# A decoder layer on one core: the order of the routed experts, and what becomes of those without tokens

## The chip, the cores and the metric

The kernel runs on one core of one Trainium2 chip. The metric is the device time of one execution in microseconds (us), as the median over several runs. TensorE is called PE here, its weight loads PEld, VectorE DVE, ScalarE ACT, GpSimd POOL and SyncE SP; SP issues most DMAs.

## What is computed

A post-norm decoder layer over 4 sequences of 512 tokens (2048 tokens, width 512): self-attention, then a quantised cross part, then a mixture of experts, each followed by a residual and a layer norm. The change touches only the third part:

```python
scores = sigmoid(xf @ gate_w.T)                    # 2048 tokens x 16 experts
sg = (scores + expert_bias).reshape(T, 4, 4)       # four groups of four experts
gidx = top_k(sg.max(axis=-1), 2)                   # the two best groups of a token
idx = top_k(where(group chosen, sg, -inf), 4)      # four experts of a token
w = scores[idx] / sum(scores[idx])
h = silu(xf @ w1[e]) * (xf @ w3[e])                # w1, w3: 512 x 352 for each expert
y = sum over the four experts of w * (h @ w2[e])   # w2: 352 x 512
z = silu(xf @ sw1) * (xf @ sw3) @ sw2              # shared part, as two experts of 352
out = layernorm(x + y + z)
```

How many tokens an expert gets is known only when the router has run, on the chip.

## The kernel before

**Stages.** Attention and the quantised part run sequence by sequence. The shared part runs over 16 tiles of 128 tokens (n = 0 to 15), each with two halves s = 0 and 1, the two shared experts; tiles 0 to 7 lie among the last sequence's quantised part, tiles 8 to 15 run alone. Between the halves of these tiles (`between`) DVE does the work of routing in slices: `totals` at (8, 1), `places` at (9, 0), `slots` at (9, 1), then one-hot tables up to tile 14, and `owners`, `firsts` and `sources` at the end. Each small operation of a slice waits for the one ahead of it (`link`). DVE runs a slice ahead of its own part of that half, the product `hg` that PE transposes next (`turned`), so PE can come to wait for a long slice.

**Routed tiles.** The pairs of a token and an expert are laid out by expert, each expert padded to whole tiles of 128 rows: `ntile` is the number of tiles of each expert (before: at least one), `base` and `tend` where its tiles begin and end, and all tiles together make up to 80. `tiles` writes out one body for each: the first 63 always run, then bodies in groups of two, each behind a flag: group g runs where 63 + 2g is at most the number of tiles. A body j multiplies tile j with w1 and w3 (`up`), transposes the next gathered tile, and does the last product of tile j-1 (`down_routed`), so that one body more than there are tiles is always run. POOL gathers the rows of tile j+3 and adds those of tile j-1 to the result in memory by an indirect DMA, one after the other.

**Weights.** The weights of an expert go from memory into one of two raw buffers (`room`); ACT and DVE then split each into a high and a low part (`split`: three copies of ACT, three subtractions of DVE), into one of two buffers of `w_s`. The split of an expert is done in the first tile of the expert ahead of it: `first_i` marks these bodies, `need_i` gives the number to wait for and `buf_i` the buffer. The numbers count the two shared experts first, so that routed expert e is number e + 2. SP's queue loads the weights by `expert(e, par)`: it waits until the split of number e has emptied the raw buffer (`s_wlo`, `s_w2lo`), and until all loads ahead have landed (`s_wup`, `s_wdown`). Experts 0 and 1 are loaded at tiles 2 and 3 of the shared part, the others in a loop that comes behind it.

Of the kernel before, what the change touches and what calls it, by code (L numbers as in the profile page):

```python
# [8 lines left out]
I32 = mybir.dt.int32  # L9
# [5 lines left out]
P = 128  # L15
# [19 lines left out]
def decoder_layer(nc, x, fside, ctxw, Wqkv, bqkv, Wo, bo, gate_w, ebias, w1, w2, w3, sw1, sw2, sw3, out):  # L35
# [20 lines left out]
    with ExitStack() as ctx:  # L56
# [403 lines left out]
        first_f = se("first_f", [P, RT])  # L460

# [18 lines left out]
        s_slotT = sem("s_slotT")  # L480
        s_oha = sem("s_oha")
# [8 lines left out]
        NLOW, NPLACE = 31, 37  # L490
# [54 lines left out]

        MUST = TOPK * T // P
# [69 lines left out]
        def _(sp):  # L616
# [3 lines left out]
            def expert(e, par):  # L620

                sp.wait_ge(s_wlo, 2 * (e + 1))
                apart(sp)
                sp.wait_ge(s_wup, 32 * (e + SH))
                apart(sp)
                weights(sp, s_wup, [(w1_r[:, par], w1_v[:, bass.ds(e, 1)]), (w3_r[:, par], w3_v[:, bass.ds(e, 1)])])
                sp.wait_ge(s_w2lo, e + 1)
                apart(sp)
                sp.wait_ge(s_wdown, 32 * (e + SH))
                apart(sp)  # L630
                weights(sp, s_wdown, [(w2_r[:, par, 0:NKF - 1, :], w2[bass.ds(e, 1), 0:W2K, :].rearrange("e (k p) d -> p (e k) d", p=P)),
                             (w2_r[0:F - W2K, par, NKF - 1, :], w2[bass.ds(e, 1), W2K:F, :].rearrange("e p d -> p (e d)"))])
# [13 lines left out]
            def half(kind, n, s, par):  # L646
# [6 lines left out]
                if isinstance(n, int) and 2 <= n < 4:  # L653
                    expert(n - 2, par)
# [85 lines left out]
            with sp.Fori(1, E // 2) as e2:  # L740
                for par in range(2):
                    expert(2 * e2 + par, par)
# [6 lines left out]
            for g in range(NT // FG):  # L749
                rows = slice(FG * g, FG * (g + 1))  # L750
                sp.wait_ge(s_cy, FG * (g + 1))
                sp.dma_start(o_v[:, rows], fin[:, rows, :]).then_inc(s_out, 16)
            sp.wait_ge(s_out, 16 * (NT // FG))
# [561 lines left out]
        def _(dve):  # L1315
# [23 lines left out]

            def places():  # L1340
# [5 lines left out]
                link(dve.tensor_scalar(ntile[:, :], ntile[:, :], 1.0, None, ALU.max))  # L1346
                pe2 = wa[:, 0:E * E].rearrange("p (e k) -> p e k", e=E)
                link(dve.tensor_tensor(pe2, ntile[:, :].rearrange("p (o e) -> p o e", o=1).to_broadcast([P, E, E]),
                                       tri16[:, :, :], ALU.mult))
# [49 lines left out]
            def firsts():  # L1399

                link(dve.tensor_scalar(need_f[:, :], need_f[:, :], float(E - 1), float(SH + 1), ALU.min, ALU.add))
# [3 lines left out]
                link(dve.scalar_tensor_tensor(out=first_f[:, :], in0=need_f[:, :], scalar=float(E + SH), in1=first_f[:, :],  # L1405
# [7 lines left out]
                link(dve.tensor_tensor(run_f[:, 0:NG], jrow[:, GSTART:RT:GROUP, 0], tend[:, E - 1:E].to_broadcast([P, NG]),  # L1413
# [400 lines left out]
```

## Time and profile before

| what | us |
|---|---|
| median of 3 runs | 1440.59 |
| lowest and highest of them | 1435.06, 1440.94 |
| the profiled execution, its own time | 1438.92 |
| span of its trace | 1437.2 |

The span is the stretch from the first to the last instruction in the trace; 1.7 us of the execution lie around it. All times of rows are microseconds from the start of the span, and lengths of single instructions are in us in a list in order of time, in ns in the groups. A row of PE gives a run of matmuls of one line; what stands in brackets is how long the engine was idle ahead of it, and what released it. The granted clock of PE is given as a share of its full 2.4 GHz; 0.50 is the lower level of 1.2 GHz.

### The profile page before, as it was taken

What the parts mean: (1) busy time and instruction counts of PE and PEld (TensorE: products, weight loads), DVE (VectorE), ACT (ScalarE), POOL (GpSimd) and SP (SyncE); (2) the same over time, 40 slices, a digit from 0 to 9 for tenths busy, and PEclk for the clock granted to TensorE, in tenths of its full rate; (3) what the DMA queues carried; (4) which work ended last, traced back from release to release, by engine and by line L of the source; (5) the groups of instructions that cost most, each with busy time, mean ns of one, the idle gap of its engine ahead of it and who ended that gap; (6) DMA issues with size and microseconds to landing.
All of it is one profiled execution on the core that took longest, in us unless ns stands there. A gap on an engine that the chain in (4) does not pass through costs nothing.

```text
span 1437.2 us, 24171 instructions
## 1 busy us (share of the span) xinstructions
PE 1318.4 (92%) x7367; PEld 984.6 (69%) x7375; DVE 868.4 (60%) x1455; ACT 440.0 (31%) x651; POOL 405.1 (28%) x496
## 2 busy tenths in 40 slices
PE   7998899979999899969998998999999999999991
PEld 3554455434554445458888887999999999888891
DVE  2442777578776877697766776334343344766534
ACT  1123144411542144423220003223232233554423
POOL 1022002400150014200101671434443443443542
PEclk9897999999999999989999999999999999999996
DMA  8351335206321433422210010745463465868447
GB/s 287 99 129 45 115 91 147 76 28 177 90 74 58 145 91 89 157 68 90 99 65 30 30 38 31 205 85 133 81 145 76 77 145 137 243 177 270 89 75 257
DMA packets 89664, 163.26 MB, mean 114 GB/s; under 512 B 8544, under 2 KB 29536, under 8 KB 89520
## 3 DMA queue, kind: packets, MB, share of 16 engines
q1 hardware_dynamic: 72640, 121.83, 27.2%
q0 software_dynamic: 16896, 39.86, 14.1%
q8 instruction: 64, 1.05, 0.3%
q14 instruction: 64, 0.52, 0.1%
HBM read 112.64 MB, written 49.02 MB: 112 GB/s over the span
## 4 chain that ended last, share of the span: by engine, by line
PE 67%; DVE 13%; issue 9%; DMA 6%; ACT 3%; POOL 1%; SPq 1%; DVEq 1%; ACTq 0%; POOLq 0%
PE psR L1153 12%; PE psUA L1053 11%; PE psUB L1053 11%; PE psY L1060 8%; PE psR L1060 4%; PE psOT L1274 4%; PE psR L1243 4%; PE psST L1257 3%; DMA sx_d<-yg,dst_i 2%; PE psTX L1036 2%; PE psTH L1069 2%; DMA room<-in_L_ffn_w_dram 2%; PE psR L1167 1%; DVE nm L1652 1%; DVE xs L1568 1%
## 5 line engine op out<-in xcount | busy, mean ns | idle before, releaser
L1053 PE MATMUL psUA<-w_s,xgT 128*128 (+1 forms) x1284 | 237.5, 334 | 10.8 <-DVE xgT L1450 4.1
L1053 PE MATMUL psUB<-w_s,xgT 128*128 (+1 forms) x1284 | 225.1, 324 | 0.0
L1053 PEld LDWEIGHTS psUA<-w_s,xgT 128*128 128x128 f32 x1284 | 208.2, 191 | 17.0 <-issue 7.1
L1053 PEld LDWEIGHTS psUB<-w_s,xgT 128*128 128x128 f32 x1284 | 211.0, 190 | 0.0
L861 POOL DMA_INDIRECT sx_d<-yg,dst_i x74 | 122.1, 1649 | 272.2 <-ACT yg L943 203.7
L905 ACT ACTIVATE silg<-psUA 128x352 f32<-128x352 f32 x107 | 49.6, 464 | 394.5 <-PE psUB L1053 394.5
L1060 PE MATMUL psY<-w_s,hgT 128*128 (+3 forms) x621 | 162.6, 406 | 0.0
L822 POOL TENSOR_SCALAR_AFFINE_SELECT pT<-pT 128x128 f32<-128x128 f32 (+1 forms) x192 | 61.7, 338 | 307.3 <-ACT pT L983 307.1
L1459 DVE SCALAR_TENSOR_TENSOR hg<-silg,cws,psUB 128x352 f32<-128x352 f32 x75 | 43.4, 579 | 170.0 <-ACT silg L905 170.0
L1652 DVE TENSOR_REDUCE nm<-psR 128x1 f32<-128x128 f32 (+3 forms) x256 | 113.3, 485 | 44.6 <-PE psR L1245 40.6
L1060 PEld LDWEIGHTS psY<-w_s,hgT 128*128 128x128 f32 (+1 forms) x621 | 113.8, 191 | 22.0
L1153 PE MATMUL psR<-xT,room 128*128 128x512 f32 x256 | 116.6, 602 | 1.4 <-ACT xT L953 1.4
L1465 DVE CAST hgT<-psTH 128x384 fp32r<-128x384 f32 x107 | 59.5, 556 | 92.5 <-PE psTH L1069 88.5
L848 POOL DMA_INDIRECT xg<-x_d,src_i x78 | 97.7, 1252 | 60.4 <-issue 22.2
L1243 PE MATMUL psR<-kst,qst 96*128 96x256 f32 (+2 forms) x256 | 94.8, 439 | 13.9 <-DMA kst<-scr_d 4.5
L983 ACT ACTIVATE pT<-psST 128x512 f32<-128x512 f32 (+1 forms) x128 | 83.7, 704 | 62.7 <-PE psST L1257 61.6
L1330 DVE TENSOR_TENSOR w_s<-room,w_s (+2 forms) x54 | 88.0, 1666 | 17.6 <-ACT w_s L896 16.2
L1060 PE MATMUL psR<-w_s,hgT 128*128 (+1 forms) x333 | 86.7, 404 | 0.0
L1153 PEld LDWEIGHTS psR<-xT,room 128*128 128x128 f32 x256 | 47.8, 193 | 55.1 <-issue 51.1
L1274 PE MATMUL psOT<-pT,v_s 128*32 128x256 f32 (+3 forms) x512 | 81.2, 446 | 0.1
L1278 PE MATMUL psDEN<-pT,hot 128*32 128x256 f32 (+3 forms) x512 | 81.1, 446 | 0.0
L896 ACT CAST w_s<-room (+2 forms) x54 | 73.5, 1403 | 19.7 <-DVE xr L1667 9.5
(229 smaller groups left out, 1920.6 us busy)
## 6 DMA issues: line engine op xcount, KB each, us to landing
room<-in_L_ffn_w_dram SPq DMA_DIRECT2D x32, 704.0 KB, 6.3
scr_d<-qhl SPq DMA_DIRECT2D x32, 512.0 KB, 3.7
qst<-scr_d SPq DMA_DIRECT2D x48, 256.0 KB, 4.0
kst<-scr_d SPq DMA_DIRECT2D x48, 256.0 KB, 6.1
room<-in_L_ffn_w_dram SPq DMA_DIRECT2D x16, 512.0 KB, 6.0
xt<-in_x_dram SPq DMA_DIRECT2D x4, 1024.0 KB, 7.5
xr<-in_x_dram SPq DMA_DIRECT2D x4, 1024.0 KB, 5.0
breg<-in_fside_BxS2xS_dram SPq DMA_DIRECT2D x4, 1024.0 KB, 8.2
```

The lines of the kernel that those rows point to most:

```text
L848: pool.indirect_dma_start(xg[:, slot, :], None, x2_d, bass.IndirectOffsetOnAxis(ap=src_i[:, j:j + 1], axis=0)).then_inc(s_gat[slot], 16)
L861: pool.indirect_dma_start(sx_d, bass.IndirectOffsetOnAxis(ap=dst_i[:, j:j + 1], axis=0), yg[:, par, :], None, compute_op=ALU.add).then_inc ...
L896: act.copy(hi, raw).then_inc(s_whi, 1)
L983: act.activation(pT[:, h % 4, lo:hi], psST[:, lo:hi], ACT.Exp, scale=SCALE).then_inc(s_exp, 1)
L1053: mm = pe.matmul(t[:, 0:F], xgT[:, par, a_, c * P:(c + 1) * P], w[:, buf, b_, c, :], start=(c == 0 and n == 0), stop=(c == C - 1 and n == ...
L1060: mm = pe.matmul(psy[:, :], hgT[0:kn, a_, k * P:(k + 1) * P], w2_s[0:kn, buf, b_, k, :], start=(first and k == 0 and n == 0), stop=(last_ ...
L1153: mm = pe.matmul(out_, l, r, start=(n == 0), stop=(n == len(pairs) - 1))
L1243: pe.matmul(t[:, 0:w], qst[0:96, i, j, q * P:(q + 1) * P], kst[0:96, i, j, 0:w], start=True, stop=False)
L1274: pe.matmul(psOT[HD * j:HD * (j + 1), kb * P:S], v_s[:, kb, h * HD:(h + 1) * HD], pT[:, h % 4, cols], start=(kb == 0), stop=(kb == ST - 1) ...
L1278: mm = pe.matmul(psDEN[q0:q0 + HD, kb * P:S], hot[:, g, :], pT[:, h % 4, cols], start=(g == 0 and kb == 0), stop=(g == C - 1 and kb == ST ...
L1330: dve.tensor_tensor(lo, raw, hi.bitcast(F32), ALU.subtract).then_inc(s_wlo if n in UP else s_w2lo, 1)
L1652: done(dve.tensor_reduce(nm[:, n, q:q + 1], at.bank(x, q)[:, 0:(q + 1) * P], AX.X, ALU.max, negate=True))
```

## The change

Experts are put in an order: first those that have tokens, by number, and then those without. An expert without tokens now has no tile. `order`, a new function that runs within `places`, makes the order in DVE, together with a table of 48 integers (`who_i`): at each place the expert that stands there, and the two numbers that SP has to wait for. `live` holds how many experts have tokens; the limits in `firsts` that were constants of 16 experts are now taken from it, and the number of tiles (`total_f`) is summed on its own. SP reads three numbers of the table into registers for each place ahead of a load. Since the table is made at tile 9, the loads of the first two places stand at tiles 11 and 12 instead of 2 and 3, and the loop of the other loads is written out.

```diff
+        FIRST_LOAD = MERGED + 3
...
-            def expert(e, par):
-
-                sp.wait_ge(s_wlo, 2 * (e + 1))
-                apart(sp)
-                sp.wait_ge(s_wup, 32 * (e + SH))
+            def expert(q, par):
+
+                if q == 0:
+                    sp.wait_ge(s_who, 1)
+                e = sp.value_load(who_i[0:1, q:q + 1], min_val=0, max_val=E - 1)
+                downs = sp.value_load(who_i[0:1, E + q:E + q + 1], min_val=1, max_val=E + SH)
+                ups = sp.value_load(who_i[0:1, 2 * E + q:2 * E + q + 1], min_val=2, max_val=2 * (E + SH))
+                sp.wait_ge(s_wlo, ups)
+                sp.wait_ge(s_wup, 32 * (q + SH))
                 apart(sp)
                 weights(sp, s_wup, [(w1_r[:, par], w1_v[:, bass.ds(e, 1)]), (w3_r[:, par], w3_v[:, bass.ds(e, 1)])])
...
-                if isinstance(n, int) and 2 <= n < 4:
-                    expert(n - 2, par)
+                if isinstance(n, int) and FIRST_LOAD <= n < FIRST_LOAD + 2:
+                    expert(n - FIRST_LOAD, n - FIRST_LOAD)
...
-            with sp.Fori(1, E // 2) as e2:
-                for par in range(2):
-                    expert(2 * e2 + par, par)
+            for q in range(2, E):
+                expert(q, q % 2)
...
+            def order():
+
+                link(dve.tensor_scalar(turn[:, :], offs[:, NT, :], 0.0, None, ALU.is_gt))
+                inner = lambda t: t.rearrange("p (o e) -> p o e", o=1).to_broadcast([P, E, E])
+                outer = lambda t: t.rearrange("p (e o) -> p e o", o=1).to_broadcast([P, E, E])
+                same = wa[:, 0:E * E].rearrange("p (e k) -> p e k", e=E)
+                more = wb_[:, 0:E * E].rearrange("p (e k) -> p e k", e=E)
+                link(dve.tensor_tensor(same, inner(turn[:, :]), outer(turn[:, :]), ALU.is_equal))
+                link(dve.tensor_tensor(same, same, tri16[:, :, :], ALU.mult))
+                link(dve.tensor_tensor(more, inner(turn[:, :]), outer(turn[:, :]), ALU.is_gt))
+                link(dve.tensor_tensor(same, same, more, ALU.add))
+                link(dve.tensor_reduce(bysize[:, :], same, AX.X, ALU.add))
+                link(dve.tensor_reduce(live[:, 0:1], turn[:, :], AX.X, ALU.add))
+                link(dve.tensor_scalar(live[:, 1:2], live[:, 0:1], 2.0, -1.0, ALU.mult, ALU.add))
+                link(dve.tensor_scalar(live[:, 2:3], live[:, 0:1], float(SH), None, ALU.add))
+                link(dve.tensor_copy(turn[:, :], bysize[:, :]))
+
+                link(dve.tensor_tensor(same, outer(turn[:, :]), inner(turn[:, :]), ALU.is_gt))
+                link(dve.tensor_tensor(more, inner(turn[:, :]), jrow[:, 0:E, :].to_broadcast([P, E, E]), ALU.is_equal))
+                link(dve.tensor_tensor(more, more, inner(jrow[:, 0:E, 0]), ALU.mult))
+                link(dve.tensor_reduce(who_f[:, 0:E], more, AX.X, ALU.add))
+                link(dve.tensor_scalar(who_f[:, E:2 * E], jrow[:, 0:E, 0], 1.0, live[:, 2:3], ALU.add, ALU.min))
+                link(dve.tensor_scalar(who_f[:, 2 * E:3 * E], who_f[:, E:2 * E], 2.0, None, ALU.mult))
+                dve.tensor_copy(who_i[:, :], who_f[0:1, :]).then_inc(s_who, 1)
+
             def places():
...
-                link(dve.tensor_scalar(ntile[:, :], ntile[:, :], 1.0, None, ALU.max))
+                link(dve.tensor_reduce(total_f[:, :], ntile[:, :], AX.X, ALU.add))
+                order()
                 pe2 = wa[:, 0:E * E].rearrange("p (e k) -> p e k", e=E)
                 link(dve.tensor_tensor(pe2, ntile[:, :].rearrange("p (o e) -> p o e", o=1).to_broadcast([P, E, E]),
-                                       tri16[:, :, :], ALU.mult))
+                                       pe2, ALU.mult))
...
-                link(dve.tensor_scalar(need_f[:, :], need_f[:, :], float(E - 1), float(SH + 1), ALU.min, ALU.add))
+                link(dve.tensor_scalar(need_f[:, :], need_f[:, :], float(SH + 1), live[:, 2:3], ALU.add, ALU.min))
...
-                link(dve.tensor_tensor(run_f[:, 0:NG], jrow[:, GSTART:RT:GROUP, 0], tend[:, E - 1:E].to_broadcast([P, NG]),
+                link(dve.tensor_tensor(run_f[:, 0:NG], jrow[:, GSTART:RT:GROUP, 0], total_f[:, :].to_broadcast([P, NG]),
                                        ALU.is_le))
```

DVE's instructions of `places` at tile 9, half 0, before; `breg` is the scratch in which the 16 by 16 tables are made, and the last row is the product that PE waits for:

```order
L1345 TENSOR_REDUCE ntile<-breg 128x16
L1346 TENSOR_SCALAR ntile<-ntile 128x16
L1348 TENSOR_TENSOR breg<-ntile,tri 128x256
L1350 TENSOR_REDUCE base<-breg 128x16
L1351 TENSOR_TENSOR tend<-base,ntile 128x16
L1352 TENSOR_TENSOR pos<-psR,offs 128x256
L1353 SCALAR_TENSOR_TENSOR pos<-base,pos 128x256
L1455 TENSOR_TENSOR hg<-silg,psUB 128x352
```

The same place after the change, from the same first instruction on:

```order
L1382 TENSOR_REDUCE ntile<-breg 128x16
L1383 TENSOR_REDUCE total_f<-ntile 128x1
L1354 TENSOR_SCALAR turn<-offs 128x16
L1359 TENSOR_TENSOR breg<-turn 128x256
L1360 TENSOR_TENSOR breg<-breg,tri 128x256
L1361 TENSOR_TENSOR breg<-turn 128x256
L1362 TENSOR_TENSOR breg<-breg 128x256
L1363 TENSOR_REDUCE bysize<-breg 128x16
L1364 TENSOR_REDUCE live<-turn 128x1
L1365 TENSOR_SCALAR live<-live 128x1
L1366 TENSOR_SCALAR live<-live 128x1
L1367 COPY turn<-bysize 128x16
```

The rest of `order` follows (three operations of 256 columns, a sum over 256 columns, two of 16 columns and a copy of 48 integers), and then the rows of before from the table of `ntile` on; 18 instructions are new here and one is gone, all ahead of `hg`.

SP's queue behind the shared part, before: the loop over pairs of experts with the four loads of each (two of w1 and w3, two of w2); `ISA` are waits and signals.

```order
L740 ISA
L624 ISA
L393 ISA
L393 DMA room<-in_L_ffn_w_dram 128x4x352 x2
L393 DMA room<-in_L_ffn_w_dram 128x2x512
L393 ISA
L393 DMA room<-in_L_ffn_w_dram 96x512
L622 REGISTER_ALU
```

The same after the change, from the last store of the shared part (`sx_d`) on, for one place of the order:

```order
L655 DMA sx_d<-yg 128x512 x3
L632 TENSOR_LOAD who_i
L632 ISA x2
L633 TENSOR_LOAD who_i
L633 ISA x2
L634 TENSOR_LOAD who_i
L634 ISA x2
L393 ISA
L393 DMA room<-in_L_ffn_w_dram 128x4x352 x2
L393 DMA room<-in_L_ffn_w_dram 128x2x512
L393 ISA
L393 DMA room<-in_L_ffn_w_dram 96x512
```

Three reads of the table into registers now stand ahead of the loads of each place, behind the last load of the place ahead of it.

## Rows read from the trace of the kernel before

**Rows 1.** The page, busy time and share of the span by engine.

```profile
PE 1318.4 (92%) x7367; PEld 984.6 (69%) x7375; DVE 868.4 (60%) x1455; ACT 440.0 (31%) x651; POOL 405.1 (28%) x496
```

**Rows 2.** Stretches: engines' busy time, PE's granted clock, DMA's share, GB/s.

```profile
788.08:876.00 87.92, 87.89 (x504) 78.17 (x504) 69.59 (x104) 10.43 (x18) 54.04 (x59) 0.98 0.09 31
900.00:1220.00 320.00, 319.53 (x1892) 296.13 (x1892) 131.44 (x202) 92.80 (x155) 130.92 (x95) 1.00 0.53 120
1220.00:1309.00 89.00, 84.53 (x486) 75.19 (x484) 64.37 (x72) 50.69 (x61) 40.51 (x24) 1.00 0.81 228
```

**Rows 3.** Line 554: PE's sequencer reading a group's flag, ns min/median/max, starts.

```profile
L554 PEldq TENSOR_LOAD <-run_i x7: 300/303/965, 1314.3 to 1390.6; - x7
```

**Rows 4.** PE in order of time: `up` of bodies 58 to 61 (start, length).

```profile
1285.63 2.18 PE L1053 MATMUL psUA<-w_s,xgT 128*128 x12 [0.25 <-DVE xgT L1450]
...
1293.42 2.21 PE L1053 MATMUL psUA<-w_s,xgT 128*128 x12 [0.24 <-DVE xgT L1450]
...
1300.98 2.18 PE L1053 MATMUL psUA<-w_s,xgT 128*128 x12 [0.24 <-DVE xgT L1450]
...
1309.08 2.18 PE L1053 MATMUL psUA<-w_s,xgT 128*128 x12 [0.24 <-DVE xgT L1450]
```

**Rows 5.** The same of bodies 67, 68, 73 and 74.

```profile
1350.85 2.18 PE L1053 MATMUL psUA<-w_s,xgT 128*128 x12 [1.15 <-issue]
...
1358.29 2.19 PE L1053 MATMUL psUA<-w_s,xgT 128*128 x12 [0.24 <-DVE xgT L1450]
...
1391.94 2.19 PE L1053 MATMUL psUA<-w_s,xgT 128*128 x12
...
1398.68 2.19 PE L1053 MATMUL psUA<-w_s,xgT 128*128 x12
```

**Rows 6.** DVE in order of time, within `places` at (9, 0).

```profile
774.54 0.42 DVE L1345 TENSOR_REDUCE ntile<-breg 128x16 f32<-128x256 f32 x1
774.99 0.17 DVE L1346 TENSOR_SCALAR ntile<-ntile 128x16 f32<-128x16 f32 x1
775.20 0.42 DVE L1348 TENSOR_TENSOR breg<-ntile,tri 128x256 f32<-128x256 f32 x1
...
777.41 0.52 DVE L1455 TENSOR_TENSOR hg<-silg,psUB 128x352 f32<-128x352 f32 x1 [0.20 <-ACT silg L905]
```

**Rows 7.** PE in order of time: transposes at (9, 0) and (9, 1), later gather.

```profile
778.74 0.49 PE L1069 MATMUL psTH<-ident,hg 128*128 128x128 f32 x3
...
783.30 2.35 PE L1060 MATMUL psY<-w_s,hgT 128*128 128x512 f32 x9
787.48 0.55 PE L1069 MATMUL psTH<-ident,hg 128*128 128x128 f32 x3 [1.83 <-DVE hg L1455]
...
881.58 1.12 PE L1036 MATMUL psTX<-ident,xg 128*128 128x128 f32 x4 [3.20 <-DMA xg<-x_d,src_i]
```

**Rows 8.** Stretches again: three in which PE's granted clock is low.

```profile
37.00:51.00 14.00, 12.97 (x44) 8.20 (x45) 7.76 (x16) 0.00 (x0) 0.00 (x0) 0.52 0.70 189
788.00:791.50 3.50, 3.45 (x14) 3.42 (x14) 3.39 (x5) 0.00 (x0) 2.09 (x4) 0.58 0.00 0
881.00:887.00 6.00, 5.42 (x17) 4.44 (x18) 0.69 (x1) 0.92 (x2) 0.00 (x0) 0.50 0.15 47
```

**Rows 9.** SP's queue in order of time: single issues of weights (start, length).

```profile
1286.95 0.38 SPq L393 DMA_DIRECT2D room<-in_L_ffn_w_dram  x1
1289.67 0.37 SPq L393 DMA_DIRECT2D room<-in_L_ffn_w_dram  x1
1293.94 0.38 SPq L393 DMA_DIRECT2D room<-in_L_ffn_w_dram  x1
```

**Rows 10.** Line 744: SP's one read of a register from a table, ns.

```profile
L744 SPq TENSOR_LOAD <-fin_i x1: 485/485/485, 1315.0 to 1315.0; - x1
```

**Rows 11.** Scatters issued from 1305 to 1320 and 1320 to 1343, us to landing.

```profile
sx_d<-yg,dst_i POOLq DMA_INDIRECT x2, 8.7
...
sx_d<-yg,dst_i POOLq DMA_INDIRECT x4, 4.7
```

More of the change, by code:

```diff
@@ L460, in decoder_layer @@
         first_f = se("first_f", [P, RT])
+        bysize = se("bysize", [P, E])
+        turn = se("turn", [P, E])
+        live = se("live", [P, 3])
+        total_f = se("total_f", [P, 1])
+        who_f = se("who_f", [P, 3 * E])
+        who_i = se("who_i", [1, 3 * E], I32)
         stW = ctx.enter_context(ExitStack())
@@ L480, in decoder_layer @@
         s_slotT = sem("s_slotT")
+        s_who = sem("s_who")
         s_oha = sem("s_oha")
@@ L489, in decoder_layer @@
         s_cc = sem("s_cc")
-        NLOW, NPLACE = 31, 37
+        NLOW, NPLACE = 47, 53
         assert NT % FG == 0
@@ L618, in load_x @@
                 sp.dma_start(xg[:, n % 3, :], xn_v[:, n]).then_inc(s_xs[n % 3], 16)
-            def expert(e, par):
-                sp.wait_ge(s_wlo, 2 * (e + 1))
-                apart(sp)
-                sp.wait_ge(s_wup, 32 * (e + SH))
+            def expert(q, par):
[6 more added lines that the diff above has]
+                sp.wait_ge(s_wup, 32 * (q + SH))
                 apart(sp)
                 weights(sp, s_wup, [(w1_r[:, par], w1_v[:, bass.ds(e, 1)]), (w3_r[:, par], w3_v[:, bass.ds(e, 1)])])
-                sp.wait_ge(s_w2lo, e + 1)
-                apart(sp)
-                sp.wait_ge(s_wdown, 32 * (e + SH))
+                sp.wait_ge(s_w2lo, downs)
+                sp.wait_ge(s_wdown, 32 * (q + SH))
                 apart(sp)
@@ L752, in _ @@
                 sp.dma_start(o_v[:, rows], fin[:, rows, :]).then_inc(s_out, 16)
+            sp.wait_ge(s_wup, 32 * (E + SH))
+            sp.wait_ge(s_wdown, 32 * (E + SH))
             sp.wait_ge(s_out, 16 * (NT // FG))
@@ L1404, in firsts @@
                 link(dve.tensor_tensor(first_f[:, 1:RT], need_f[:, 1:RT], need_f[:, 0:RT - 1], ALU.is_gt))
-                link(dve.scalar_tensor_tensor(out=first_f[:, :], in0=need_f[:, :], scalar=float(E + SH), in1=first_f[:, :],
+                link(dve.scalar_tensor_tensor(out=first_f[:, :], in0=need_f[:, :], scalar=live[:, 2:3], in1=first_f[:, :],
                                               op0=ALU.is_lt, op1=ALU.mult))
```

## The prediction, made before the changed kernel was run

> **What bounds the kernel now.** I read the engines' shares first: PE is busy 92% of the span [rows 1], so whatever ends last must mostly be PE. The stretches say where: behind tile 9 of the shared part PE is busy 87.89 of 87.92 us, in the routed tiles up to 1220 it is busy 319.53 of 320, and only from 1220 to 1309, where experts of one tile follow each other, it idles, 4.5 of 89 us, with the DMA engines at 0.81 [rows 2]. A delay that reaches PE before tile 10 is therefore paid to the end, and a body that is not run is gained in full. What a body costs is the distance of the `up` products of two bodies: 1398.68 - 1391.94 = 6.74 us in a plain one [rows 5].
>
> **What the data say.** The reference's router on its inputs gives the experts, by number, 1879, 987, 1932, 592, 624, 66, 1, 612, 2, 8, 28, 0, 731, 39, 691 and 0 tokens. Experts 11 and 15 have none; the closest any token comes to choosing one of them is 0.28 in the score, so rounding on the chip does not change that. In tiles this is 15, 8, 16, 5, 5, 1, 1, 5, 1, 1, 1, 0, 6, 1, 6, 0: 72, and 74 with at least one each. Group g runs where 63 + 2g is at most the number of tiles, so that 74 gives groups 0 to 5 and bodies 0 to 74. The trace agrees: PE reads a group's flag 7 times, for six groups that run and one that doesn't [rows 3]. 72 tiles give groups 0 to 4, bodies 0 to 72. One empty expert fewer, 73 tiles, would still run 75 bodies; with both gone two bodies go.
>
> **What is removed.** Expert 11's tile is body 59, among the experts of one tile, where each body also splits the next expert's weights: 1300.98 - 1293.42 = 7.56 us [rows 4]. Its neighbours take 7.79 (58) and 8.10 (60), the latter with a wait for the last load of that run; which of them is really dropped depends on how the loads fall, so 7.2 to 8.3, and I take 7.56. The other body falls at the end: 6.74. Expert 15's weights are no longer split, which stood in body 67: 1358.29 - 1350.85 = 7.44, less 6.74, is 0.70 [rows 5]. In front of body 67 PE also idled 1.15 for nothing the profile shows; it may stay or go. **Sum: 7.56 + 6.74 + 0.70 = 15.0 us gained, between 14.3 and 16.9.**
>
> **What is added on DVE.** At (9, 0) 18 instructions come in and one goes. Each waits for the one ahead, so the price is the distance of two starts: 774.99 - 774.54 = 0.45 us for one of 256 columns, 775.20 - 774.99 = 0.21 for one of 16 [rows 6]. Nine have 256 columns (seven table operations, two sums), nine are small: 9 x 0.45 + 9 x 0.21 - 0.21 = 5.7 us. The Trainium skill ("VectorE: DVE Perf Modes", the section "The TRN2 errata — SBUF-src ops pay a fixed extra latency per instruction") has a table of 58 cycles plus one for each column at 0.96 GHz, 0.33 us for 256 columns and 0.08 for 16, by which the sum would be about 3.6 us and waits of 0.04; the same section reports a fixed part nearer to 150 cycles, and this trace's 0.42 and 0.17 [rows 6] side with the latter.
>
> What is queued behind these on DVE is `hg` of (9, 0), and PE's transposes wait for it. DVE idled 0.20 ahead of `hg` [rows 6], so it now starts at 777.41 - 0.20 + 5.7 = 782.9 and ends at 783.4. PE, which transposed at 778.74 without a wait, is free then, and starts at about 783.5: **4.7 us idle where there were none** [rows 7].
>
> How much of that stays is a matter of the next half and of PE's clock. At (9, 1) PE already waits for DVE: 1.83 us, until 787.48 [rows 7], and behind this the clock falls, 0.58 on average over 3.5 us [rows 8], a loss of 0.42 x 3.5 = 1.5 us. Behind the longer idle of 3.20 us at 881.58 [rows 7] it is at 0.50, its lower level of 1.2 GHz, for 6 us, a loss of 3.0 [rows 8]. So behind 4.7 us of idle I expect a loss L, nearer to 3.0 than to 1.5. At (9, 1) the later of two paths now counts. PE's: from transpose to the end of the down product it took 783.30 + 2.35 - 778.74 = 6.9 us, so it is there at 783.5 + 6.9 + L = 790.4 + L, which is 2.9 + L later than 787.48. DVE's: it starts 4.7 later, saves some 0.2 since the sum of the tile ahead no longer waits, and arrives 4.5 later. With L = 3.0 PE is later by 5.9 and finds `hg` ready, so the idle of 1.83 and its loss of 1.5 behind it don't come again: 5.9 - 1.5 = **4.4 us lost**. With L = 1.5 both paths meet at 4.5, and 3.0 are left; where the second loss returns in spite of that, it is 5.9. POOL's one-hot tables wait for the same DVE chain, but it shifts with PE, and PE did not wait for them before.
>
> **What is added and moved on SP.** Three reads of a table, 0.49 us each [rows 10] and, with two rows of checks behind each, 0.70 by that one case, 2.1 us for each place. They stand between the last issue of a place and the wait for its first load to land. In the tight run the second pair of one expert's loads begins at 1289.67, ends with its second issue about a microsecond later, and the next expert's waits until 1293.94 [rows 9], so that more than 3 us cover 2.1: nothing. If that cover went, 2.1 us would be added to each link of the chain of loads there. The loads of the first two places go from tiles 2 and 3 to 11 and 12. In front they release DMA time on which no row of PE waits; at their new place the table is two tiles old and the DMA share is 0.09 [rows 2], and the first split that needs them comes at the end of tile 15, four tiles on: nothing. The loads of the two empty experts still run, at the end of the order.
>
> **The sum.** -15.0 + 4.4 = -10.6 us. Against the profiled execution, 1438.92 us (its span of 1437.2 and 1.7 around it), that is 1428.3; against the median of 1440.59, which lies 1.7 above, 1430.0. I give **1429.0**. The bounds are -16.9 + 3.0 = -13.9 and -14.3 + 5.9 = -8.4: 1425.0 by the profiled execution to 1432.2 by the median.
>
> **The rivals.**
>
> *The clock stays low for longer.* In the first attention pass, also behind an idle PE, the granted clock is 0.52 over 14 us [rows 8], a loss of 6.7. With L = 6.7 PE is 9.6 later at (9, 1) and 8.1 remain: -15.0 + 8.1 = -6.9, 1432.0 to 1433.7. For it: the idle of 4.7 us is longer than either of the two near it. Against: PE is dense on both sides, and after 1.83 and 3.20 us it came back within 3.5 and 6. [...]
>
> *The last load crowds the scatters.* The load of the last place waits for expert 14's split, now at body 65, seven bodies from the end; before, the load of expert 15 waited for expert 13's split, at body 60. Scatters land in 8.7 us beside loads and in 4.7 without [rows 11], and they go one by one. Two slow ones leave a debt of 2 x (8.7 - 6.74) = 3.9 us, which shrinks by up to 2 us in a body; I expect it paid by the end. If it isn't, the end is up to 3.9 later: 1432.2 to 1433.9.
>
> *Slower: SP's reads pace the loads.* This decides where the three reads of a place outlast the cover of 3 us, from about 1.0 us for a read with its checks. At 2 us each, 6 us stand where 3 were free; the chain of loads of experts 8 to 14 has some six links, each 3 us longer, and since PE waits for each: 6 x 3 = 18 us, -10.6 + 18 = +7.4, 1446.3 to 1448.0. For it: nothing but one row has its price, and reads of other engines have a longest of 0.97 us [rows 3]. Against: their median is 0.30.
>
> *The bodies stay.* If a token did choose expert 11 or 15 on the chip, 73 tiles run 75 bodies, as now, and only a split or two go: -0.7 + 4.4 = +3.7, 1442.6 to 1444.3.
>
> **How the numbers follow.** The forecast has 0.75, the clock 0.10, the scatters 0.08, SP's reads 0.05, the bodies 0.02. About 0.5%, 7.2 us, is what a measurement of this kernel can tell from no change. Within the forecast the gain is over that by all its bounds; the two rivals behind it end close to 1433.4, where this line is, and count half. Faster by over 0.5%: 0.75 x 0.96 + 0.09 = 0.81, taken down to 0.78 for what I have not seen; within 0.5%: 0.17; slower: 0.05, SP's reads. The range holds the forecast's bounds and the two nearer rivals: 1424.0 to 1434.0.
>
> **What would show it.** In the new trace PE reads the flag 6 times and runs 73 bodies; `up` of the last one starts some 10.6 us earlier than 1398.68; at (9, 0) DVE spends 5.7 us more between its table of tiles and `hg`, PE idles 4.7 there and next to nothing at (9, 1), with about 6 us of low clock between; SP's issues of weights keep their distances of 7 to 9 us in the run of small experts. It is wrong if PE does not idle at (9, 0), if 75 bodies run, or if bodies 56 to 59 take more than 8.3 us each.

## The result, and the profile after

The changed kernel takes 1423.35 us (median of 4 runs, 1420.84 to 1424.41), the kernel before on the same chip 1437.82 (4 runs, 1434.82 to 1440.94): a ratio of 0.9897, with a 95% interval of 0.9875 to 0.9918. It is faster, as forecast, and by more than forecast: 1429.0 was predicted, with a range of 1424 to 1434, and the median lies 0.65 us below its lower end. The profiled execution took 1422.76 us, its span is 1421.0.

PE's share is what it was [rows 1], with 80 matmuls fewer among the records. The page's line of engines:

```profile
PE 1303.1 (92%) x7287; PEld 970.8 (68%) x7295; DVE 859.6 (60%) x1458; ACT 428.6 (30%) x639; POOL 394.6 (28%) x492
```

The flag of a group is read six times in place of seven [rows 3], so five groups run, and 73 bodies. Below it SP's reads of the table, ns min/median/max and starts, three for each of 16 places, of which the first of a place stands here:

```profile
L562 PEldq TENSOR_LOAD <-run_i x6: 300/305/888, 1313.3 to 1375.1; - x6
...
L632 SPq TENSOR_LOAD <-who_i x16: 263/272/691, 814.6 to 1306.8; - x16
L632 SPq FUSED_REGOPS  x16: 152/152/179, 815.4 to 1307.1; - x16
L632 SPq SEQ_ASSERT  x16: 18/18/33, 815.6 to 1307.3; - x16
```

DVE in order of time at (9, 0) (start, length), the place of [rows 6]: the sum of tiles, the first two and the last operation of `order`, and `hg`:

```profile
772.65 0.17 DVE L1383 TENSOR_REDUCE total_f<-ntile 128x1 f32<-128x16 f32 x1
772.85 0.17 DVE L1354 TENSOR_SCALAR turn<-offs 128x16 f32<-128x16 f32 x1
773.06 0.42 DVE L1359 TENSOR_TENSOR breg<-turn 128x256 f32<-128x256 f32 x1
...
778.45 0.18 DVE L1375 CAST who_i<-who_f 1x48 int32<-1x48 f32 x1
...
780.58 0.52 DVE L1493 TENSOR_TENSOR hg<-silg,psUB 128x352 f32<-128x352 f32 x1
```

PE in order of time: the transposes of (9, 0) and (9, 1) and the gather at the end of tile 15, which answer to [rows 7]; then `up` of bodies 57 to 60 [rows 4], and of the last two bodies [rows 5]:

```profile
781.15 0.90 PE L1081 MATMUL psTH<-ident,hg 128*128 128x128 f32 x3 [4.58 <-DVE hg L1493]
781.71 3.83 PE L1065 MATMUL psUA<-w_s,xgT 128*128 128x352 f32 x12
...
787.68 2.35 PE L1072 MATMUL psY<-w_s,hgT 128*128 128x512 f32 x9
790.03 0.55 PE L1081 MATMUL psTH<-ident,hg 128*128 128x128 f32 x3
...
882.88 0.66 PE L1048 MATMUL psTX<-ident,xg 128*128 128x128 f32 x4 [3.06 <-DMA xg<-x_d,src_i]
...
1276.87 2.19 PE L1065 MATMUL psUA<-w_s,xgT 128*128 x12
...
1285.23 2.19 PE L1065 MATMUL psUA<-w_s,xgT 128*128 x12 [0.24 <-DVE xgT L1488]
...
1292.45 2.19 PE L1065 MATMUL psUA<-w_s,xgT 128*128 x12 [0.22 <-DVE xgT L1488]
...
1301.35 2.18 PE L1065 MATMUL psUA<-w_s,xgT 128*128 x12 [0.24 <-DVE xgT L1488]
...
1376.42 2.18 PE L1065 MATMUL psUA<-w_s,xgT 128*128 x12
...
1383.15 2.18 PE L1065 MATMUL psUA<-w_s,xgT 128*128 x12
```

The idle of 4.58 us at (9, 0) is new, the idle of 1.83 at (9, 1) is gone. The stretches (us, busy times, granted clock, DMA share, GB/s) show the low clock around it, and PE as dense as before in the rest [rows 2]:

```profile
778.00:781.00 3.00, 0.00 (x0) 0.00 (x0) 2.76 (x9) 0.00 (x0) 0.00 (x0) 0.59 0.00 0
781.00:786.00 5.00, 4.85 (x19) 4.83 (x20) 4.50 (x7) 0.00 (x0) 0.00 (x0) 0.56 0.30 105
...
791.00:876.00 85.00, 84.78 (x495) 74.86 (x494) 68.05 (x98) 10.43 (x18) 53.38 (x59) 1.00 0.24 83
895.00:1220.00 325.00, 324.40 (x1920) 299.81 (x1921) 135.47 (x207) 93.67 (x156) 134.16 (x97) 1.00 0.53 121
1220.00:1308.00 88.00, 83.56 (x484) 75.02 (x483) 61.34 (x69) 46.63 (x57) 39.77 (x24) 1.00 0.80 226
```

### The profile page after: what moved, and what is told of

Read it like the earlier page. It is cut to its first block, busy times and chain, and to the rows that moved or that the text cites. A ratio compares the mean times of both kernels' runs of the same rounds, so it can differ in the third digit from the quotient of the medians.

```text
span 1421.0 us, 23906 instructions
## 1 busy us (share of the span) xinstructions
PE 1303.1 (92%) x7287; PEld 970.8 (68%) x7295; DVE 859.6 (60%) x1458; ACT 428.6 (30%) x639; POOL 394.6 (28%) x492
## 3 DMA queue, kind: packets, MB, share of 16 engines
q0 software_dynamic: 16448, 38.81, 13.9%
## 4 chain that ended last, share of the span: by engine, by line
PE 71%; DVE 13%; issue 7%; DMA 4%; ACT 3%; POOL 1%; SPq 0%; DVEq 0%; ACTq 0%; POOLq 0%
PE psR L1165 12%; PE psUA L1065 12%; PE psUB L1065 12%; PE psY L1072 9%; PE psR L1072 5%; PE psOT L1286 4%; PE psR L1255 4%; PE psST L1269 3%; PE psTX L1048 2%; PE psTH L1081 2%; PE psR L1179 2%; DVE nm L1690 1%; PE psR L1257 1%; DVE xs L1606 1%; DVE xs L1591 1%
## 5 line engine op out<-in xcount | busy, mean ns | idle before, releaser
L1065 PE MATMUL psUA<-w_s,xgT 128*128 (+1 forms) x1260 | 233.5, 335 | 7.9 <-DVE psTH L1664 3.8
L1065 PE MATMUL psUB<-w_s,xgT 128*128 (+1 forms) x1260 | 219.8, 324 | 0.0
L1065 PEld LDWEIGHTS psUA<-w_s,xgT 128*128 128x128 f32 x1260 | 204.7, 192 | 14.1 <-issue 5.2
L1065 PEld LDWEIGHTS psUB<-w_s,xgT 128*128 128x128 f32 x1260 | 205.9, 189 | 0.0
L873 POOL DMA_INDIRECT sx_d<-yg,dst_i x72 | 115.9, 1609 | 267.2 <-ACT yg L955 216.3
L860 POOL DMA_INDIRECT xg<-x_d,src_i x76 | 93.8, 1235 | 58.4 <-issue 22.2
L1342 DVE TENSOR_TENSOR w_s<-room,w_s (+2 forms) x48 | 78.4, 1667 | 19.2 <-ACT w_s L908 18.8
L854 POOL TENSOR_SCALAR breg<-jrow,lo_f 128x128 bf16<-128x128 f32 x64 | 56.7, 902 | 79.4 <-DVE lo_f L1403 66.8
```

The source lines that it names most:

```text
L860: pool.indirect_dma_start(xg[:, slot, :], None, x2_d, bass.IndirectOffsetOnAxis(ap=src_i[:, j:j + 1], axis=0)).then_inc(s_gat[slot], 16)
L873: pool.indirect_dma_start(sx_d, bass.IndirectOffsetOnAxis(ap=dst_i[:, j:j + 1], axis=0), yg[:, par, :], None, compute_op=ALU.add).then_inc ...
L1065: mm = pe.matmul(t[:, 0:F], xgT[:, par, a_, c * P:(c + 1) * P], w[:, buf, b_, c, :], start=(c == 0 and n == 0), stop=(c == C - 1 and n == ...
L1342: dve.tensor_tensor(lo, raw, hi.bitcast(F32), ALU.subtract).then_inc(s_wlo if n in UP else s_w2lo, 1)
```

## The two traces cut at the same places

A difference of two spans mixes the change with what else differs between two executions. So the traces are cut at starts of `up` that all kernels have. A column of this table is the distance of two of them; each kernel is one profiled execution, the first is that of before, and "with order" says whether `order` runs and where. The kernels other than before and after are told below.

| kernel | order | first shared `up` starts | (9, 0) to (15, 1) | (15, 1) to body 4 | body 56 to the last `up` | last `up` to the end |
|---|---|---|---|---|---|---|
| before | none | 616.49 | 99.37 | 44.39 | 128.50 | 38.52 |
| before_again | none | 614.10 | 99.25 | 43.15 | 129.28 | 37.23 |
| before_third | none | 617.04 | 99.27 | 44.19 | 131.23 | 38.49 |
| loads_late | none | 614.35 | 99.40 | 44.49 | 128.48 | 37.45 |
| dead_order | (9, 0) | 614.11 | 103.62 | 43.89 | 129.34 | 37.04 |
| order_only | (9, 0) | 619.25 | 103.57 | 42.82 | 128.26 | 37.04 |
| bodies_75 | (9, 0) | 615.11 | 103.10 | 42.59 | 126.58 | 37.36 |
| after | (9, 0) | 615.48 | 103.14 | 42.50 | 113.23 | 37.85 |
| after_again | (9, 0) | 608.65 | 103.19 | 43.14 | 112.41 | 39.08 |
| after_third | (9, 0) | 610.68 | 103.35 | 42.98 | 112.48 | 39.83 |
| const_order | (9, 0) | 617.07 | 103.57 | 46.65 | 112.25 | 37.83 |
| reads_x3 | (9, 0) | 618.13 | 103.16 | 43.02 | 116.59 | 37.29 |
| order_later | (11, 0), (14, 0) | 613.59 | 99.23 | 47.21 | 112.41 | 38.57 |
| order_mid | (11, 0) | 613.62 | 100.02 | 43.02 | 112.29 | 38.13 |

Between body 4 and body 56 all but one take 353.55 to 354.02; bodies_75 has 355.05. From the first shared `up` to (8, 0) each takes 140.84 to 141.01. So what the change does lies in the third and the fifth column: **+3.9 us** at tiles 9 to 14 (103.2 against 99.3), and in the routed end, by the medians of the five executions that run expert 11 in its place (the first five rows) and of the six that skip both experts and have no reads added, 112.41 - 129.28 = **-16.9**. Together -13.0.

## The experiments

Theory A: the terms of the sum hold in kind, and what the first pair of profiles shows beyond them is PE's clock, which falls in one execution and not in the other. Theory B: something held at nothing gives some 3 us more, the moved loads first of all. Ratios are to the kernel before on the same chip, with their 95% intervals.

**The same kernels again.** No edit; after_again ran with the next three experiments, after_third with the three behind those, the two of before with the last ones.

> The changed kernel once more, beside the kernel before. Theory A (the sum of the prediction holds, and the 3 to 4 us beyond it in the first pair of runs are the luck of PE's clock, which falls behind the same idle of 1.90 us in one execution and not in the other): about 11.7 us faster than before, from 15.5 us gained in the routed tiles and 3.8 lost at tile 9, give or take 2. Theory B (something in the change gives 3 us that the prediction held at nothing): 14 to 15 us faster again.

Measured 1422.57 us against 1432.78: 0.9938 (0.9910 to 0.9966), a gain of 8.9 us by the ratio. That is under A's 9.7 to 13.7, but the interval (4.9 to 12.9) reaches into it; B's 14 to 15 lie outside.

> The changed kernel once more, unchanged. Between two points that both traces have, the change's own terms are by now: routed bodies -15.3 to -16.1, the half of (9, 0) +3.8, so about -11.7 in all; the rest of each difference lies ahead of the shared tiles, where both kernels have the same instructions, and in single halves where the PE clock fell in one execution and not in the other. Theory A (the terms hold, the rest is the clock): 0.992 of the time before, that is -9 to -14 us, and a first shared `up` that starts anywhere from 608 to 617. Theory B (the change gains some 3 us more by something not in the sum): 0.9895 or less, and a stretch behind (9, 1) that is shorter than in both profiled executions of the changed kernel so far.

Measured 1421.95 against 1437.17: 0.9901 (0.9870 to 0.9931), 14.2 us, a little over A's 14 and short of B's 0.9895; B's other sign, a shorter stretch behind (9, 1), is not there. With the first 0.9897, 14.8 us, the three mean 12.6, beside the 13.0 of the table. So neither theory holds as a whole: the change's own terms give more than A's 11.7, and what they give more lies in the routed end, in what the bodies and splits that go are worth, not in the moved loads.

> The kernel before, unchanged, against itself. Three profiled executions of the changed kernel give the same terms to within 0.9 us from one shared half to a later one (3.77 to 3.98 us more from (9, 0) to (15, 1), 15.3 to 16.2 less from body 56 to the last `up`), but starts of the first shared `up` from 608.7 to 615.5. Besides, the stretch from (15, 1) to body 4 is 42.5 to 43.1 us there and 44.4 before, which no term of the sum holds. Theory A (those 1.3 to 1.9 us are the clock, which was low for 6.8 us in the profile of before and for 3.4 in the changed kernel, behind the same 3.1 us of idle): a second execution of before shows 42.5 to 43.5 there at least once in two, and a ratio of 1.000 with an interval as wide as the others', some 0.005. Theory B (they belong to the change): 44.4 again, in each execution of before.

> The kernel before a third time, one look: the same two theories on the stretch from (15, 1) to body 4 (A: 42.5 to 43.5 at least once in this run and the one ahead; B: 44.4 in both). The half of (8, 0), 8.60 us in one execution and 7.06 in another of the same kernel, tells by the way how often the clock falls there. The first shared `up` may start anywhere from 608 to 619.

before_again measured 1434.18 us, 1.0000 (0.9977 to 1.0022) against the other runs of itself; before_third, one execution, 1441.87. The stretch from (15, 1) to body 4 was 43.15 and 44.19 in them, 44.39 in the first, so A's sign is there. It is not the change's: in before_again the clock falls 21.7 us behind the `up` of (15, 1), in after_again, after_third and reads_x3 21.2 to 21.7 us behind it, and there the stretch takes 43.15 in the one and 42.98 to 43.15 in the others. (The 46.65 of const_order holds 2.62 us of wait for the gather of body 2, besides the clock.) How far one kernel's executions differ shows at (8, 0), which no edit touches. PE's `up` there in before_again:

```profile
755.01 2.19 PE L1053 MATMUL psUA<-w_s,xgT 128*128 128x352 f32 x12 [1.95 <-DVE xgT L1450]
```

and in after_again:

```profile
749.65 3.62 PE L1065 MATMUL psUA<-w_s,xgT 128*128 128x352 f32 x12 [1.91 <-DVE xgT L1488]
```

Behind the same idle the clock stayed up in the one and fell in the other, and the half takes 7.04 or 8.61 us. In before it fell, in after it did not; this alone is 1.5 of the 16.2 us by which the first two spans differ.

**The order's price alone.** The kernel before with `order` and the sum of tiles as dead work at (9, 0):

```diff
                 link(dve.tensor_scalar(ntile[:, :], ntile[:, :], 1.0, None, ALU.max))
+                link(dve.tensor_reduce(total_f[:, :], ntile[:, :], AX.X, ALU.add))
+                order()
```

> The kernel before, in which DVE makes the whole order and its table at the same place, and nobody reads them: tiles, loads and bodies are as before. Theory A: slower by the price of the order alone, 3.8 to 4.4 us (1441.6 to 1442.2 where before stands at 1437.8), with PE idle some 4.7 us at (9, 0). Rival: the order costs less, 0 to 1 us in the median, since PE's clock makes up for it; then the prediction's 4.4 was the wrong term.

Measured 1438.77 us, 1.0044 (1.0022 to 1.0067), so 3.2 to 9.6 us slower, which holds A's 3.8 to 4.4; by the cut 103.62 against 99.3, **4.3**. This kernel keeps the operation on `ntile` that the change drops, 0.2 us of DVE, as order_only does; that is part of what it costs over the 3.9 of the changed kernel. PE at (9, 0):

```profile
779.95 0.90 PE L1076 MATMUL psTH<-ident,hg 128*128 128x128 f32 x3 [4.77 <-DVE hg L1489]
780.50 3.77 PE L1060 MATMUL psUA<-w_s,xgT 128*128 128x352 f32 x12
```

The idle and the slow `up` behind it are the order's, with nothing else of the change in the kernel. The rival's 0 to 1 us falls.

**The moved loads alone.** The kernel before with experts 0 and 1 loaded at tiles 11 and 12:

```diff
-                if isinstance(n, int) and 2 <= n < 4:
-                    expert(n - 2, par)
+                if isinstance(n, int) and FIRST_LOAD <= n < FIRST_LOAD + 2:
+                    expert(n - FIRST_LOAD, n - FIRST_LOAD)
```

> The kernel before with one part of the change alone: the weights of experts 0 and 1 are loaded at tiles 11 and 12 instead of 2 and 3. Theory A: no change, within 1 us. Theory B in one form (the loads that leave tiles 2 and 3 free something there): 2 to 3 us faster.

Measured 1434.82 us, 1.0015 (0.9991 to 1.0038), and no column of the table moves: the loads give nothing and cost nothing. Theory B in this form falls.

**The order elsewhere.** A leaner order (six operations of 12 that make the table stand at (11, 0), six at (14, 0)), with two operations more in `owners`, and the first loads at tiles 14 and 15:

```diff
-                order()
...
-                stage = {(MERGED, 1): totals, (MERGED + 1, 0): places, (MERGED + 1, 1): slots, (NT - 2, 1): owners,
+                stage = {(MERGED, 1): totals, (MERGED + 1, 0): places, (MERGED + 1, 1): slots, (MERGED + 3, 0): order, (NT - 2, 0): table, (NT - 2, 1): owners,
...
-        FIRST_LOAD = MERGED + 3
+        FIRST_LOAD = MERGED + 6
```

> The changed kernel with the order off the place where PE waits for it: empty experts get no tile, but the positions are made as before; the order is made in a shorter form at (11, 0) and (14, 0), where DVE idled over 2 us, and the first loads stand at tiles 14 and 15. Places without an expert load expert 0 again, and nobody reads that. Theory A: the 3.8 us of tile 9 come back, so about 3 to 4 us faster than the changed kernel, and PE waits 0 at (9, 0) and 1.8 at (9, 1) as before. Rival (the order cost next to nothing in the median): as fast as the changed kernel, within 1 us.

Measured 1423.03 us, 0.9930 (0.9905 to 0.9955): no clear gain over the 0.9938 of the changed kernel beside it, though the interval would hold A's 3 to 4 us. The cut decides: the 3.9 us at tile 9 are back (99.23), but the end of tile 15 took them: 47.21. PE there, and the gathers of the first routed bodies in the DMA issues from 855 to 884 us (count, median us to landing):

```profile
880.43 1.12 PE L1048 MATMUL psTX<-ident,xg 128*128 128x128 f32 x4 [6.46 <-DMA xg<-x_d,src_i]
```

```profile
room<-in_L_ffn_w_dram SPq DMA_DIRECT2D x4, 704.0 KB, 5.3
...
xg<-x_d,src_i POOLq DMA_INDIRECT x2, 7.1
```

The changed kernel has no weights on the queues there, and its gathers, which start as here 4.6 us behind the `up` of (15, 1), land in less:

```profile
sx_d<-yg SPq DMA_DIRECT2D x2, 256.0 KB, 2.7
xg<-x_d,src_i POOLq DMA_INDIRECT x2, 4.1
```

So the loads cost nothing at tiles 11 and 12, but beside the gathers they do: these land 3.0 us later. The next kernel puts the whole lean order at (11, 0), moves one fill of the one-hot tables from there to (14, 0), and leaves the loads at tiles 11 and 12:

```diff
-            at_ = (0, 0, 1, 1, 2, 3, 3, 4, 4, 5, 5, 6, 6, 7, 7, 8)[i_]
+            at_ = (0, 0, 1, 1, 3, 3, 4, 4, 5, 5, 6, 6, 7, 7, 8, 8)[i_]
```

> The changed kernel with a leaner order (12 operations on DVE in place of 18) at (11, 0), where one fill of the one-hot tables is moved on to (14, 0), and with the first loads at tiles 11 and 12 as in the changed kernel. When the order stood at (11, 0) and (14, 0) and the loads at tiles 14 and 15, (9, 0) was back at 6.28 us but the end of tile 15 took 18.00 us in place of 13.4, with 6.46 us of idle in front of the gather of the first routed body. Theory A (that loss is the loads beside the gathers, and the 3.8 us at (9, 0) are the order's whole price): (9, 0) at 6.3, (11, 0) at no more than 7.0, the end of tile 15 at 12 to 15, so 3.8 us less than the changed kernel and 15 to 16 less than before: 0.9885 to 0.990. Theory B (the price of the order goes wherever the order goes): a new idle of 2 to 4 us in front of the transposes of (11, 0), and no gain over the changed kernel.

Measured 1419.46 us, 0.9887 (0.9857 to 0.9917), beside 1421.95 and 0.9901 of the changed kernel on the same chip. PE at (9, 0) and (9, 1) is that of before again [rows 7]:

```profile
776.06 0.49 PE L1081 MATMUL psTH<-ident,hg 128*128 128x128 f32 x3
...
784.79 0.55 PE L1081 MATMUL psTH<-ident,hg 128*128 128x128 f32 x3 [1.84 <-DVE hg L1488]
```

From (9, 0) to (15, 1) it takes 100.02, 0.7 above before and 3.2 below the changed kernel, and the end of tile 15 stays at 43.02. DVE, first and last operation of the order at (11, 0) and `hg` behind it:

```profile
802.65 0.30 DVE L1354 TENSOR_SCALAR turn<-offs 128x16 f32<-128x16 f32 x1
...
806.74 0.31 DVE L1369 CAST who_i<-who_f 1x48 int32<-1x48 f32 x1
807.27 0.52 DVE L1488 TENSOR_TENSOR hg<-silg,psUB 128x352 f32<-128x352 f32 x1 [0.21 <-ACT silg L917]
```

The 12 operations of the leaner order still take 4.4 us of DVE here, against 5.8 for the 17 of `order` at (9, 0), but `hg` waits for ACT, not for it: the fill that moved away (2.4 us) and the 2.2 us that DVE idled here before make room. The half of (11, 0) takes 6.33 us (6.96 in the changed kernel), those of (11, 1) and (14, 0) 8.53 and 7.80 (8.07 and 6.97); so the 0.7 us stand where fills were moved to. Theory A by the trace: most of the price belongs to the place. What the five operations less would be worth at (9, 0) was not tried apart. The times point the same way, but their intervals overlap, so that it beats the changed kernel is not shown by them.

**A body's price, and the order without the skip.** First two bodies without a token behind the last one:

```diff
+                link(dve.tensor_scalar(total_f[:, :], total_f[:, :], 2.0, None, ALU.add))
                 link(dve.tensor_tensor(run_f[:, 0:NG], jrow[:, GSTART:RT:GROUP, 0], total_f[:, :].to_broadcast([P, NG]),
```

> The changed kernel with two added to its sum of tiles, so that 75 bodies run, the last two of them without a token; everything else is as in the changed kernel. Theory A (a body at the end costs PE its 6.74 us in full): 13.5 us more than the changed kernel, so with -11.7 for that 1.8 above before: 1.001, between 0.999 and 1.004. Theory B (a dead body's work is partly hidden, or its price is its transfers): under 10 us more than the changed kernel: 0.998 or less.

Measured 1435.52 us, 0.9991 (0.9968 to 1.0014): 13.6 above the 1421.95 of the changed kernel beside it, where A has 13.5. B's 0.998 lies within the interval too, so the trace has to decide. The last three `up`:

```profile
1383.88 2.18 PE L1065 MATMUL psUA<-w_s,xgT 128*128 x12
1390.61 2.18 PE L1065 MATMUL psUA<-w_s,xgT 128*128 x12
...
1397.34 2.18 PE L1065 MATMUL psUA<-w_s,xgT 128*128 x12
```

A body at the end costs its 6.73 in full. Then every expert keeps a tile, so that 75 bodies run and the two empty experts stand last, and the limit on splits is all 16 experts again:

```diff
-                link(dve.tensor_scalar(live[:, 2:3], live[:, 0:1], float(SH), None, ALU.add))
+                link(dve.tensor_scalar(live[:, 2:3], live[:, 0:1], 0.0, float(E + SH), ALU.mult, ALU.add))
...
+                link(dve.tensor_scalar(ntile[:, :], ntile[:, :], 1.0, None, ALU.max))
                 link(dve.tensor_reduce(total_f[:, :], ntile[:, :], AX.X, ALU.add))
```

> The changed kernel in which each expert keeps at least one tile, so that 75 bodies run, with the two empty experts in the last two places and their weights split as those of any other. The order and its price are in, the gain of fewer bodies is out. Theory A (the gain is the bodies alone): the half of (9, 0) is 3.8 longer, the tight run of one-tile experts is one body (7.5) shorter and the end one body and one split (7.5) longer: 3.8 above before, 1.0027, between 1.000 and 1.005. Theory B (taking an empty expert out of the tight run is worth more than its body, since a load less stands in the chain there): 1 to 4 us below before, 0.997 to 0.999, with bodies 56 to 59 at under 30 us together.

Measured 1439.25 us, 1.0014 (0.9993 to 1.0035): A's 1.0027 lies within, B's 0.997 to 0.999 below the interval. The order without the skip gains nothing: by the cut it loses 4.3 us at tile 9 and gains 1.0 in the routed end (128.26 against 129.28), where A has 0. It shows, though, what expert 11's body was worth. `up` of bodies 57 to 60 with expert 11 moved out:

```profile
1281.45 2.18 PE L1065 MATMUL psUA<-w_s,xgT 128*128 x12
...
1289.80 2.20 PE L1065 MATMUL psUA<-w_s,xgT 128*128 x12 [0.25 <-DVE xgT L1489]
1297.01 2.19 PE L1065 MATMUL psUA<-w_s,xgT 128*128 x12 [0.20 <-DVE xgT L1489]
...
1305.54 2.19 PE L1065 MATMUL psUA<-w_s,xgT 128*128 x12 [0.24 <-DVE xgT L1489]
```

and of bodies 59 to 61 in before_again, with it, and the waits ahead of the last two:

```profile
1287.31 2.21 PE L1053 MATMUL psUA<-w_s,xgT 128*128 x12 [0.24 <-DVE xgT L1450]
...
1295.06 0.55 PE L1069 MATMUL psTH<-ident,hg 128*128 128x128 f32 x3 [1.08 <-DVE hg L1459]
1295.85 2.18 PE L1053 MATMUL psUA<-w_s,xgT 128*128 x12 [0.24 <-DVE xgT L1450]
1303.87 0.55 PE L1069 MATMUL psTH<-ident,hg 128*128 128x128 f32 x3 [1.38 <-DVE hg L1459]
1304.66 2.18 PE L1053 MATMUL psUA<-w_s,xgT 128*128 x12 [0.24 <-DVE xgT L1450]
```

With expert 11 two bodies in a row wait, 8.54 and 8.81 us long; without it one, 8.53, and the body behind it takes 6.74. What the two wait for shows on ACT and DVE, in the split of before_again:

```profile
1289.51 2.63 ACT L896 CAST w_s<-room  x2 [0.80 <-DMA room<-in_L_ffn_w_dram]
...
1298.31 2.64 ACT L896 CAST w_s<-room  x2 [2.34 <-DMA room<-in_L_ffn_w_dram]
```

```profile
1300.16 3.16 DVE L1330 TENSOR_TENSOR w_s<-room,w_s  x2 [1.50 <-ACT w_s L896]
```

ACT's copies wait for a load, DVE's subtractions for ACT, and PE for DVE. Each of the five executions that run expert 11 in its place has two such waits of ACT for a load within bodies 58 to 60, from 0.29 to 2.87 us. order_only has one, 0.71; of the six that skip both experts, after has one, 1.11, and the others have none.

**SP's reads.** Taken away, with the order and the wait counts from constants, and tripled, with six more for each place:

```diff
-                e = sp.value_load(who_i[0:1, q:q + 1], min_val=0, max_val=E - 1)
-                downs = sp.value_load(who_i[0:1, E + q:E + q + 1], min_val=1, max_val=E + SH)
-                ups = sp.value_load(who_i[0:1, 2 * E + q:2 * E + q + 1], min_val=2, max_val=2 * (E + SH))
+                e = (0, 1, 2, 3, 4, 5, 6, 7, 8, 9, 10, 12, 13, 14, 11, 15)[q]
+                downs = q + 1
+                ups = 2 * (q + 1)
```

> The changed kernel in which the queue of weights takes experts and wait counts from constants of the program in place of the table, so that its 48 reads are gone; the table is made as before on DVE, and the queue waits for it once. Theory A (the reads, 0.45 us each by the changed kernel's trace, 1.35 for a place, lie in the cover of more than 3 us): no change against the changed kernel, bodies 56 to 59 at 30.5 to 31.5 us together, body 56 to the last `up` 112.2 to 113.3 us, 0.990 to 0.993 of the time before. Theory B (the reads pace the loads): bodies 56 to 59 together 2 us or more below 30.5.

```diff
+                for again in range(6):
+                    sp.value_load(who_i[0:1, q:q + 1], min_val=0, max_val=E - 1)
                 sp.wait_ge(s_wlo, ups)
```

> The changed kernel with six more reads of the table for each place, nine in all: 9 x 0.45 = 4.0 us between the last issue of a place and the wait for its first load. Theory A (a cover of somewhat over 3 us): the reads outlast it by about 1 us, so bodies 57 to 59, which wait for loads, get up to 1 us longer each, 0 to 3 us in all, and body 56 to the last `up` takes 112.5 to 116 us. Theory B (the cover is wider, since the wait behind the reads ends with the landing some 7 us behind the issue): nothing moves, 112.2 to 113.3 us. If the reads paced the loads already, it is 3 us for each of six places, 18 in all.

Without reads 1423.89 us, 0.9924 (0.9897 to 0.9952), and 112.25 in the routed end, where the changed kernel has 112.41 to 113.23: the three reads of a place cost nothing. With nine 1426.16, 0.9933 (0.9907 to 0.9958), and 116.59, some 4 us more: above A's 112.5 to 116, with the loss in one body where A spread it over three, and far from B's nothing and from the 18. PE in reads_x3 ahead of body 60:

```profile
1305.31 0.55 PE L1083 MATMUL psTH<-ident,hg 128*128 128x128 f32 x3 [3.21 <-DVE hg L1499]
1306.10 3.17 PE L1067 MATMUL psUA<-w_s,xgT 128*128 x12 [0.25 <-DVE xgT L1490]
```

Body 59 takes 10.68 us there (8.09 to 8.90 in the changed kernel), and the clock falls behind its wait (0.76 from 1305 to 1312), so that the next one has 8.29: some 2.5 us are the wait, 1.6 the clock. Nine reads of 0.44 us, 4.0 in all, outlast the cover, three, 1.3, do not. It lies between, as the 3 us taken from [rows 9] do, but one link of the chain paid, not six.

## Why the prediction was right in kind and short in size

**Right:** 72 tiles, 73 bodies and six reads of the flag. The order's 18 instructions: `hg` starts 10.19 us behind the `up` of (9, 0) at 770.39, where before it was 4.67 (777.41 against 772.74), 5.5 more, and with the 0.20 us of wait that is gone 5.7, as summed. PE's new idle is 4.58 us (4.7 forecast), and that of (9, 1) is gone. Loads and reads cost nothing, and none of the four rivals came: the gap between the last `up` stays at 6.73, and the tail behind it at 37 to 40 us in kernels of both kinds, so no scatter was left over.

**A little too dear:** the order, 4.4 us by the sum, 3.9 by the cut. The loss L was taken as 3.0 behind the idle. From the transposes to the end of the down product PE took 790.03 - 781.15 = 8.88 us, 2.0 more than the 6.9 at full clock: the clock was low from 778.5 on, while PE still waited, and that part of the low stretch costs nothing. So PE comes to the transposes of (9, 1) 4.9 us later than before (790.03 - 770.39 = 19.64 us behind the `up` of (9, 0), against 787.48 - 772.74 = 14.74). The loss that does not come again was taken as 1.5 and is 1.1: the half of (10, 0) takes 8.03 us and took 9.14. 4.9 - 1.1 = 3.8, next to the 3.9 of the cut.

**The step that failed is the size of expert 11's body**, 7.56, between 7.2 and 8.3. The first pair of profiles gives 7.47 (bodies 56 to 60 of before, 38.90 us, less 56 to 59 of after, 31.43), and seemed to bear it out. Over all executions it is more: five with expert 11 in the run take 38.88, 38.90, 39.87, 39.97 and 40.35 us, six that skip it 30.61 to 31.43, with a median of 30.64, so **9.2**. The price was read from the distance of two `up` in one execution in which that distance was short: 7.56, against 8.26 to 8.74 in the other four. With the body its load leaves the tight run too, and one of the two waits at its end; order_only, where both stand last, has bodies 56 to 59 in 31.0 us. That these waits end with loads is read from ACT's rows above; body and load always moved together, so the share of each was not tried apart. Expert 15's split was 1.0 to 1.3 in place of 0.70 (expert 13's body and expert 14's first together take 15.26 to 15.58 us in the five and 14.28 in after). So the removal is 16.9, the very end of its bounds, where 15.0 was taken, and the net gain 13.0, where 10.6 was. That the bound and the 16.9 agree is luck: the bound was 8.3 + 6.74 + 0.70 and the idle stretch of 1.15, and the runs have 9.2, 6.73 and 1.0.

**The range** held a net gain of 13.9, but counted it from 1438.92 and 1440.59, two times of the kernel before that were known then. On the chip of the result the kernel before itself was at 1437.82, 2.8 below the 1440.59 of the forecast; less 13.0 that makes 1424.8. The last 1.5 us no term explains, and they are within the scatter: the medians of this pair lie 14.5 us apart here, and 10.2 and 15.2 in the two later comparisons. The start of the first shared `up` alone, with the same instructions ahead of it in all kernels, lies anywhere from 608.65 to 619.25. A range should have held that to both sides.

**Its own test was too tight:** bodies 56 to 59 at more than 8.3 us each were to prove it wrong. Two of the four pass that in after, body 57 with 8.36 and body 59 with 8.90; but body 57 takes 8.30 to 8.37 in the kernel before, which has no reads, and body 59 took 8.09 in another execution of the changed kernel. That they pass 8.3 says nothing on SP's reads; const_order does.

What stays open: why the clock falls behind one idle and not behind an equal one, how the 9.2 us are shared between expert 11's body and its load, and whether order_mid is faster than the changed kernel in its time and not only in its trace.

## What to carry over

Where one engine is busy from end to end, a body that is not run is gained in full, and what a new computation costs depends on where it stands more than on how long it is: here the order costs 3.9 us where PE waits for DVE behind it, and 0.7, made with five operations less, in a half that has slack for it two tiles later. Price a piece of a tight chain by the whole run with and without it, from several executions: with a body its load goes, and here one of two waits for loads went too. And give a range the spread that the kernel before shows in its own runs, to both sides.

## What the runs showed of the hardware that was not expected

PE's granted clock does not answer to the length of an idle stretch alone. Behind 1.89 to 1.95 us at (8, 0) it fell in seven of the 14 executions, before and after_again among them, and stayed at 1.00 in the other seven, among them after and before_again. Behind 1.82 to 1.87 us at (9, 1) it fell in all six that idle there. Behind 2.95 to 3.20 us at the end of tile 15 the `up` of (15, 1) and that of body 0 lie anywhere from 12.1 to 14.7 us apart. Behind 4.56 to 4.77 us at (9, 0) it was low in all eight. The Trainium skill ("TensorE: Matmul & The Clock Gate", "HAM oscillation — how this bites in real kernels") tells of a kernel whose waits for data, each longer than 1.9 us, put the clock to half every time; these traces agree behind 4.56 to 4.77 us.

A read of a table by SP took 0.27 us and 0.17 for its two rows of checks (medians of 16), where the one row of before had 485 ns [rows 10]; the longest of the 16 first reads, 691 ns, shows how far a single row can be from a median.
